# One inverse root a unit instead of two, the row variance's root on its own, new orders on all engines, and unread products in the ramp

## What was changed

- **One root a unit.** The sums of squares of both clocks, q and k, stand in one tile of 32 columns, and one chain of ten steps (0 to 9) serves them. Its input and two of its intermediates stand in the bank of the scores (`p_s`), the others in SBUF. The mask, which is the first product into `p_s`, therefore waits for the root, and the root for the centring of the scores before it. The mask's product is split in two of 64 output rows.
- **The row variance's root** is a chain of its own: six operations on 128x1 tiles, whose second and third factors are scalar operands.
- `rotated` has 4 buffers instead of 2.
- **Orders.** The loops of all four engines are new, and several helpers are cut in two (per half, per product) so that other work can stand between the parts.
- **Ramp.** Five groups of unread identity products (14, 8, 10, 5 and 5) stand in TensorE's order at the first three rounds of its loop. The second sequence's first rows are transposed ahead of the loop.

```diff
-        rotated = sb("rotated", [128, 2, 2, COLS])
+        rotated = sb("rotated", [128, RING_V, 2, COLS])
...
+            def mask(n):
+
+                wait(pe, W.centred, n)
+                wait(pe, W.root_step, STEPS * min(n // CPU + ROOTS_BEFORE[n % CPU], UNITS))
+                for p in range(2):
+                    mm(p_s[64 * p:64 * p + 64, :], ident_b[:, 64 * p:64 * p + 64], wmask[:, n // CPU % TPB, :],
+                       start=True, stop=False, skip_group_check=True)
...
+            spin(p_f, ident[:], 14)
+            first_rows(1)
+            for i in range(UNITS + 7):
+                if i == 2:
+                    spin(p_f, ident[:], 8)
...
-            def root(n, first, last):
...
+            def split_root(s, y, a, b, c, k):
+
+                if k == 1:
+                    return v.tensor_scalar(y.bitcast(I32), s.bitcast(I32), -0.5, MAGIC, ALU.mult, ALU.add)
+                if k == 2:
+                    return v.scalar_tensor_tensor(a, y, -0.5, s, ALU.mult, ALU.mult)
+                if k == 5:
+                    return v.tensor_tensor(a, y, s, ALU.mult)
+                if k in (3, 6):
+                    return v.tensor_tensor(b, a, y, ALU.mult)
+                if k == 7:
+                    return v.tensor_tensor(c, a, y, ALU.mult)
+                if k == 4:
+                    return v.scalar_tensor_tensor(y, b, 1.5, y, ALU.add, ALU.mult)
+                return v.scalar_tensor_tensor(b, b, -10.0 / 3.0, c, ALU.add, ALU.mult)
+
+            def root(u, first, last):
+
+                width = CPU * 2 * HPC
+                s, a, b = (p_s[:, 64 * k:64 * k + width] for k in range(3))
+                y, c, out_y = (one[:, u % 2, 0:width] for one in (root_t, root_c, root_y))
                 for k in range(first, last):
+                    wait(dve, W.root_step, STEPS * u + k - (k == 7))
                     if k == 0:
+                        wait(dve, W.centred, min(CPU * u + CENTRED_BEFORE, CLOCKS))
+                        wait(dve, W.ssq_q, CPU * u + CPU)
+                        wait(dve, W.ssq_k, CPU * u + CPU)
+                        ins = v.tensor_scalar(s, ssq[:, u % 2, 0:width], 1e-24, ROOT_SCALE, ALU.max, ALU.mult)
...
+            def row_root(u, first, last):
+
+                s, y, a, z, b, r = (one[:, u % 2, :] for one in (row_s, row_y, row_a, row_z, row_b, row_r))
+                for k in range(first, last):
+                    wait(dve, W.var_in, u + 1)
+                    wait(dve, W.row_step, ROW_STEPS * u + k - 1)
+                    if k == 1:
+                        ins = v.tensor_scalar(y.bitcast(I32), s.bitcast(I32), -0.5, MAGIC, ALU.mult, ALU.add)
+                    elif k == 2:
+                        ins = v.tensor_scalar(a, y, y, s, ALU.mult, ALU.mult)
+                    elif k == 3:
+                        ins = v.tensor_scalar(z, a, 3.0, y, ALU.subtract, ALU.mult)
+                    elif k == 4:
+                        ins = v.tensor_scalar(a, z, z, s, ALU.mult, ALU.mult)
+                    elif k == 5:
+                        ins = v.tensor_scalar(b, a, 40.0 / 3.0, a, ALU.subtract, ALU.mult)
+                    else:
+                        ins = v.tensor_scalar(r, b, 80.0, z, ALU.add, ALU.mult)
+                    ins.then_inc(W.row_step, 1)
...
+                for u in at(i, 1):
+                    root(u, 2, 3)
+                    rotate_cos(CPU * u + 1, 1)
+                    root(u, 3, 6)
+                for u in at(i, 4):
+                    gate(u, 0)
+                for u in at(i, 1):
+                    root(u, 7, 8)
+                    root(u, 6, 7)
+                for u in at(i, 4):
+                    gate(u, 1)
+                    gate(u, 2)
+                for u in at(i, 1):
+                    root(u, 8, STEPS)
...
             def norm(n, s):
-                wait(pool, root_step[n % CPU], ROOT * (n // CPU + 1))
+                u, h = divmod(n, CPU)
+                first = HPC * (2 * h + s)
+                wait(pool, W.root_step, STEPS * (u + 1))
```

More of the change, by code:

```diff
@@ L233, in shifted, with half @@
             return src[:, b, TILE * t:TILE * t + TILE]
[L235 to L239, removed]
+        def half(e, first, width):
+            return slice(64 * e, 64 * e + 64), slice(first + e, first + e + width)
         @block.sync
@@ L499, in hidden, with ffn_out @@
                 ins.then_inc(w1_done[c], 1)
[L501 to L510, removed]
+            def ffn_out(u, c):
+                w = FCH[c]
+                if c == 0:
+                    wait(pe, W.v_out, turns["v"])
+                    wait(pe, W.x_next, 2 * turns["out"])
+                    turns["out"] += 1
+                wait(pe, gate_done[c], u + 1)
+                ins = mm(p_v[:, 0:TILE], w2[0:w, (u // NT) % 2, c, :], hid[0:w, c, :],
+                         start=(c == 0), stop=(c == len(FCH) - 1))
+                if c == len(FCH) - 1:
+                    ins.then_inc(W.w2_done, 1)
             def finish(w):
@@ L520, in finish @@
                 wait(pe, W.fin_add, k)
-                for half, (rows, cols) in enumerate(halves(b, TILE * t, TILE)):
-                    wait(pe, W.fin_tr, 2 * k + half)
-                    first = 128 * k + 64 * half
+                for e in range(2):
+                    rows, cols = half(e, TILE * t, TILE)
+                    wait(pe, W.fin_tr, 2 * k + e)
+                    first = 128 * k + 64 * e
                     transpose(p_q[:, first:first + 64], X[rows, b, cols], ident[rows, rows]).then_inc(W.fin_tr, 1)
-            for i in range(UNITS + 12):
-                for u in at(i, 7):
-                    probs_transposed(CPU * u)
-                for u in at(i, 6):
-                    project_low(CPU * u + 1, 1)
[L531 to L540, removed]
+            spin(p_f, ident[:], 14)
@@ new lines, in _ @@
+            first_rows(1)
+            for i in range(UNITS + 7):
+                if i == 2:
+                    spin(p_f, ident[:], 8)
+                for u in at(i, 2):
+                    probs_transposed(CPU * u)
+                    mask(CPU * u + 1)
+                for u in last_units(i, 7):
+                    finish(u)
+                for u in at(i, 2):
+                    scores(CPU * u + 1)
+                for u in at(i, 1):
+                    project_high(CPU * u, 2)
+                for u in at(i, 3):
+                    centred_rows(u)
+                if i == 1:
+                    spin(p_f, ident[:], 10)
+                for u in at(i, 0):
+                    project_high(CPU * u, 1)
+                for u in at(i, 1):
+                    project_low(CPU * u, 2)
+                for u in at(i, 0):
+                    project_low(CPU * u, 1)
+                if i == 1:
+                    spin(p_f, ident[:], 5)
+                for u in at(i, 1):
+                    transposes(CPU * u, 1)
+                for u in at(i, 0):
+                    project_high(CPU * u, 0)
+                    project_low(CPU * u, 0)
+                for u in at(i, 1):
+                    transposes(CPU * u, 0)
+                    mask(CPU * u)
+                for u in at(i, 2):
+                    attend(CPU * u)
+                for u in at(i, 1):
+                    transposes(CPU * u + 1, 1)
+                if i == 0:
+                    spin(p_f, ident[:], 5)
+                for u in at(i, 0):
+                    project_high(CPU * u + 1, 1)
+                    project_low(CPU * u + 1, 1)
+                for u in at(i, 2):
+                    probs_transposed(CPU * u + 1)
+                for u in at(i, 1):
+                    scores(CPU * u)
@@ L541, in _ @@
                     project_high(CPU * u + 1, 2)
+                for u in at(i, 3):
+                    rows_back(u)
+                for u in at(i, 1):
                     project_low(CPU * u + 1, 2)
[L543 to L575, removed]
+                for u in at(i, 0):
                     project_high(CPU * u + 1, 0)
                     project_low(CPU * u + 1, 0)
-                for u in at(i, 7):
+                for u in at(i, 2):
+                    attend(CPU * u + 1)
@@ L579, in _ @@
+                for u in at(i, 3):
+                    hidden(u, 0)
+                    hidden(u, 1)
+                for u in at(i, 1):
+                    transposes(CPU * u + 1, 0)
+                for u in at(i, 3):
+                    hidden(u, 2)
+                for u in at(i, 2):
+                    out_projection(u, 0)
                     out_projection(u, 1)
[L580 to L583, removed]
+                for u in at(i, 3):
+                    ffn_out(u, 0)
+                    ffn_out(u, 1)
+                    ffn_out(u, 2)
@@ L686, in _ @@
             add_first_attention(1)
-            split_first_rows(0)
+            dve.wait_ge(W.x_first, 2)
+            for t in range(TPB):
+                split_rows(t)
             second_norm(1)
@@ L841, in _ @@
```

(94 more changed lines are left out.)

294 lines of the change are left out of this document (134 added, 160 removed).

## What the kernel has to compute

```python
def attn_layer(x, Wqkv, qs, ksc, Wo):          # 16 heads of 64, windows of 32
    q, k, v = split(x @ Wqkv)
    q = l2norm(q) * qs                         # one root for each row and head
    k = l2norm(k) * ksc                        # and again for k
    q = q * cos * scale + rotate_half(q) * sin * scale
    k = k * cos / scale + rotate_half(k) * sin / scale
    ...                                        # windowed scores, mask, softmax, times v
    return out @ Wo
def ffn_layer(x, g, bln, W1, b1, W2, b2):
    xn = (x - mu) / jnp.sqrt(var + 1e-05) * g + bln   # one root for each row
    a, gate = split(xn @ W1 + b1)
    return a * gelu(gate) @ W2 + b2
for i in range(6):
    x = attn_layer(shift_tokens(x), ...) + x
    x = ffn_layer(shift_tokens(x), ...) + x
```

## Where the time went without the edit

| what | value |
|---|---|
| time, median of 3 runs (lowest to highest) | 486.89 us (486.81 to 487.62) |
| span of the profiled execution, slowest core; the page gives no other time for it | 485.4 us (all cores: 482.9 to 485.4) |
| busy TensorE / VectorE / ScalarE / GpSimd | 92% / 89% / 82% / 67% |
| busy VectorE from 200 to 400 us | 189.0 us of 200 |
| granted TensorE clock, 0 to 30 us / 30 to 50 us / 50 to 460 us / after that | 1.00 / 0.91 / 1.00 / 0.85 |
| chain that ended last, by engine | TensorE 32%, VectorE 29%, GpSimd 17%, issue 13%, ScalarE 6% |

### Its profile

One profiled execution on the slowest core, in us unless ns is written; L12 is line 12 of the kernel. 1 busy time (PEld: TensorE's weight loads), 2 busy tenths in 40 slices (PEclk: granted clock), 3 DMA queues, 4 the chain that ended last, 5 costly groups with the idle time before them and its releaser, 6 DMA issues.

```text
span 485.4 us, 14593 instructions; the slowest of 8 cores (482.9 to 485.4 us)
## 1 busy us (share of the span) xinstructions
PE 448.8 (92%) x5158; PEld 367.6 (76%) x5158; DVE 432.7 (89%) x1238; ACT 399.4 (82%) x775; POOL 327.5 (67%) x299
## 2 busy tenths in 40 slices
PE   9847779999999999999999999999999999999975
PEld 7735668788788778778788778778878877878873
DVE  3789999999999999999999999999999999999744
ACT  3626769989899889999989999989899888888851
POOL 5467786885886875877876867867868775576300
PEclk9989999999999999999999999999999999999988
DMA  6632100271100360100351100450110410110100
GB/s 179 171 100 77 45 18 19 61 215 33 46 18 18 84 194 29 48 18 18 108 172 28 47 22 13 127 168 14 46 34 2 131 35 1 46 34 3 51 7 12
DMA packets 20403, 30.21 MB, mean 62 GB/s; under 512 B 2158, under 2 KB 12396, under 8 KB 19692
## 3 DMA queue, kind: packets, MB, share of 16 engines
q1 hardware_dynamic: 19532, 27.70, 19.5%
q10 hardware_dynamic: 800, 1.57, 1.2%
HBM read 18.00 MB, written 0.26 MB: 38 GB/s over the span
## 4 chain that ended last, share of the span: by engine, by line
PE 32%; DVE 29%; POOL 17%; issue 13%; ACT 6%; DMA 1%; DVEq 1%; SPq 0%; POOLq 0%; ACTq 0%
POOL rotated L1149 10%; POOL rotated L1137 6%; PE bank L451 5%; PE bank L421 5%; PE bank L380 4%; DVE turned L710 4%; DVE ssq L715 4%; DVE rotated L698 3%; PE bank L402 3%; PE bank L381 3%; PE bank L387 3%; DVE total L768 3%; ACT squares L968 2%; PE bank L433 2%; DVE hid L795 2%
## 5 line engine op out<-in xcount | busy, mean ns | idle before, releaser
L1149 POOL TENSOR_TENSOR rotated<-rotated,root_y 128x512 f32<-128x512 f32 x96 | 99.3, 1045 | 105.5 <-DVE root_y L612 101.7
L1137 POOL TENSOR_TENSOR rotated<-rotated,turned 128x512 f32<-128x512 f32 x96 | 123.1, 1283 | 0.7 <-DVE rotated L698 0.2
L968 ACT ACTIVATE squares<-bank 128x512 f32<-128x512 f32 x96 | 56.7, 594 | 26.9 <-PE bank L387 26.8
L380 PE MATMUL bank<-w_lo,xs_hi 128*128 128x512 f32 x144 | 65.9, 457 | 6.5 <-DVE rotated L698 5.6
L402 PE MATMUL bank<-ident,rotated 128*128 128x128 f32 x384 | 59.4, 280 | 10.0 <-POOL rotated L1149 9.9
L698 DVE TENSOR_TENSOR rotated<-bank,tab 128x512 f32<-128x512 f32 x96 | 65.6, 683 | 1.4 <-ACT squares L968 0.5
L890 ACT ACTIVATE pt<-bank 64x512 f32<-64x512 f32 x96 | 56.9, 592 | 11.2 <-PE bank L433 8.9
L710 DVE TENSOR_TENSOR turned<-bank,tab 128x512 f32<-128x512 f32 x96 | 63.3, 680 | 1.0 <-issue 0.5
L715 DVE TENSOR_REDUCE ssq<-squares 128x8 f32<-128x512 f32 x96 | 62.9, 676 | 0.0
L402 PEld LDWEIGHTS bank<-ident,rotated 128*128 128x128 f32 x384 | 42.9, 141 | 25.8 <-POOL rotated L1149 22.8
L451 PEld LDWEIGHTS bank<-pt,vring 128*64 128x64 f32 x1536 | 51.0, 137 | 14.2 <-issue 11.8
(11 more groups left out here) (116 smaller groups left out, 876.0 us busy)
## 6 DMA issues: line engine op xcount, KB each, us to landing
vring<-vring SPq DMA_DIRECT2D x48, 192.0 KB, 2.5
raw<-in_wqkv SPq DMA_DIRECT2D x5, 1536.0 KB, 8.6
wo<-in_wo SPq DMA_DIRECT2D x6, 512.0 KB, 6.2
w<-in_w SPq DMA_DIRECT2D x6, 341.0 KB
raw<-in_wqkv ACTq DMA_DIRECT2D x2, 768.0 KB, 9.1
vring<-vring SPq DMA_DIRECT2D x24, 64.0 KB, 2.3
qks<-in_qks SPq DMA_DIRECT2D x6, 128.0 KB, 3.3
w<-in_w SPq DMA_DIRECT2D x6, 128.0 KB
```

The costliest lines, as they stand in the source:

```text
L380: mm(dst[:], xh, w_lo[:, buf, cols], start=True, stop=False)
L1137: gp.tensor_tensor(x, x, turned[:, n % 2, s, :], ALU.add).then_inc((W.add_q, W.add_k)[s], 1)
L1149: gp.tensor_tensor(x, x, root_y[:, n % 2, HPC * s:HPC * s + HPC].unsqueeze(2).to_broadcast([128, HPC, DH]), ALU.mult).then_inc((W.norm_q, ...
```

## A guess before measuring

The prediction took VectorE's order, with the loop through it, as the bound. From 486.9 us it took 9 us for the steady units and 0.9 us for the last variance's root, giving 477 us, range 466 to 488 us.

## Measured

New time over old: 0.984, so faster.

The changed kernel takes 479.39 us (median of 4 runs, 479.07 to 480.11) against 487.17 us for the kernel before on the same chip (median of 4): a ratio of 0.984, 95% interval 0.983 to 0.986, so 7.8 us less. The difference lies well outside the interval, though it is under 2%. The profiled execution spans 478.2 us on its slowest core, against 485.4 us. All cores gain (482.9 to 485.4 us before, 475.5 to 478.2 after).

The account below looks back on a forecast made before the run.

Parts of the forecast that it names:

- VectorE, with the loop through it, bounds the kernel before: Steady part: VectorE, busy 94.5 of 100 us, 16.9 of 17.9 us a unit, taken as the bound.
- The rival: Steady loop: shared scores' bank and one root for both clocks add 0.2 us a unit, about 491 us; slower had chance 0.17.
- VectorE's order gets 0.6 to 0.7 us a unit shorter: Steady part: 18 root operations and gaps removed, sixteen added; 15 us over 23 units if VectorE alone bounds it.
- The rest of the loop takes back about a third: Steady part: ScalarE (91% busy) and TensorE take over, leaving about 0.4 us a unit, 9 us.
- The split mask costs at most 0.21 us a clock: TensorE, mask product in two halves: at most another 0.21 us a clock, if the halves do not overlap.
- The last variance's root gets 0.9 us shorter at the end: End of the kernel: this root on the path goes from 1.9 us to about 1.0 us with six short steps.
- The drain otherwise equal: End of the kernel, apart from the last variance's root: no term in the forecast's sum.
- The ramp comes out even: Ramp: products lifting the 0.91 clock gain at most 1 us; first root's wait for both clocks' squares costs about as much.

## Afterwards

### Why the forecast held, and which of its steps did not

**The main cause.** The kernel before was bound by VectorE's order. The change shortened that order by 1.47 us a unit, above all by putting independent work behind small steps that had stood back to back; 0.5 us of it reached the unit, 10.1 us over twenty units, and the drain gave some of that back, so that 487.17 us became 479.39. Leaving six of 18 root steps out of the kernel before, with all else as it was, took it from 488.06 to 470.52 us, and VectorE had waited 0.07 us in a unit of 17.9: VectorE was the bound. Putting the changed kernel's root steps back to back, with the same operations, took it from 479.39 to 512.65 us, slower than the kernel before; freeing those grouped steps of each other, in the same order, brought it to 484.96 us: 27.7 of the 33.3 us are gaps behind steps whose follower needs them. From its start to the next start such a step of 32 columns took 0.21 to 0.24 us, and about 0.1 us with an independent follower. What the new orders of the other engines and the four buffers of `rotated` gave by themselves was not tested.

**One root instead of two** did not pay by itself. From start to start, waits left out, the kernel before spent 3.50 us a unit on 18 steps in two chains, 16 of them dependent. One root and a row root of its own, back to back, spend 3.68 us; interleaved, 2.40 us. In durations the two forms are equal too, about 3.2 us a unit. What the new form may give is freedom to spread its steps; whether the old two chains could have been spread as well was not tried.

**Point by point.**

- *VectorE, with the loop through it, bounds the kernel before: right.* It had 0.07 us of waits a unit in 17.9 us.
- *The rival, that the shared bank and the one root lengthen the loop by 0.2 us a unit, to 491 us: did not come.* The unit got 0.5 us shorter. From 150 to 400 us the root waited only for its own last sum of squares, 0.2 us a unit, and the profile shows no wait of the mask on TensorE for the root. In a kernel whose steps are all back to back the unit did get longer, 19.0 us; with those steps freed of each other, in the same bank, it was 17.8 us.
- *VectorE's order gets 0.6 to 0.7 us a unit shorter: too little.* It got 1.47 us shorter. The term was built from mean durations and a guess at the gaps; the saving of a next operation that starts before a step has ended, about 0.1 us a step, was not in it. The root steps gave 1.11 us of it, 3.50 to 2.40 us. The row root's six steps were priced at 0.144 us each from an operation with immediates alone; the other five read one or two columns as scalar operands and took 0.20 to 0.27 us. The gaps hidden by other work were worth more than that error. Another 0.36 us came from operations that the forecast did not look at. Of this 0.26 us are the two halves of Y and of X, the rows after the attention's and after the feed-forward's addition: before they started at 265.21, 265.51, 265.87 and 266.25 us and the next operation at 266.64; after, with X's halves in the other order, at 241.72, 242.03, 242.24, 242.63 and 242.89 us. An operation that starts on the same partition as the one before it started 0.21 us (behind a half of Y) and 0.26 us (behind a half of X) later, before that one had ended; one that starts on another partition came 0.30 to 0.39 us later, after its end. Before, all four steps were of the second sort, after, two. The Trainium skill, page "VectorE: DVE Perf Modes", section "Two Vector instructions with no wait between them", says that an instruction whose operands start in another group of 32 partitions than those before it is held until all earlier ones have finished; these starts agree with it. The softmax's four reductions gave 0.23 us: before, three of them were followed at once by the operation that needs them, 0.72 us later (255.54 to 256.26 us), after, one; the others have independent work behind them, 0.60 us later (243.49 to 244.09 us). Other operations took 0.13 us of it back.
- *The rest of the loop takes back about a third: too little.* It took back 1.0 of 1.47 us, as a wait of 0.83 us for the exponents and 0.2 us for the last sum of squares. The two mis-sized terms nearly cancelled, which is luck: 0.4 us a unit was forecast and 0.5 us measured, 9 us over 23 units and 10.1 us over twenty. The forecast named ScalarE's and TensorE's load as the reason. It is a round trip instead, for most of it: X on VectorE, then two copies, a table load of 1.28 us and the exponents on ScalarE, then VectorE's total. With 0.8 and 1.6 us more on VectorE a unit, that wait stayed 0.83 us. In the traces it comes with ScalarE's new order: before, these exponents stood ahead of the copy of X, started before X was written, and VectorE's total did not wait for them. No run put them back.
- *The split mask costs at most 0.21 us a clock: right.* Its two halves took 0.24 us from their start to the next product's start (224.39 to 224.63 us), where the whole one took 0.31 us (254.03 to 254.34 us).
- *The last variance's root gets 0.9 us shorter at the end: wrong.* From the variance's operation to ScalarE's `f_x` it took 463.56 to 465.66 us, 2.10 us, where it had taken 474.37 to 476.33 us, 1.96 us. At the end there is no other work to hide behind, and three fewer steps are paid for by scalar operands. Lines of the chain after show the price of one, 0.28 us and about 0.1 us to the next (`DVEq` is the queue of VectorE, `row_a` one of the row root's steps):

```profile
464.01 0.28 DVE row_a L802
464.30 0.03 issue
464.32 0.02 DVEq L104
464.34 0.05 issue
464.39 0.22 DVE row_z L804
```

- *The drain otherwise equal (nothing was put into the sum for it): wrong.* From the 21st unit to the end it grew by 2.1 us on the slowest cores, and by 3.6 us by the medians of the eight cores. Four final additions now stand after everything, 1.18 us apart; with two of them moved ahead the kernel took 478.15 instead of 479.39 us. The granted clock was 0.67 from 460 us on, where it had been 0.85 on the slowest core before. From 460 to 475 us it was 0.64 to 0.84 on all eight cores after, and 1.00 on seven of the eight before. The last unit's twelve hidden products took 2.93 us instead of 2.60 on these two cores, but on the other cores before anything from 1.82 to 2.93 us. How the rest of the loss divides between the clock, the additions and the order of the last units was not settled.
- *The ramp comes out even: nearly, for wrong sizes.* On the slowest cores it grew by 0.85 us, by the medians of the eight cores it shrank by 0.9. The unread products are worth 3.6 us of the time (483.00 us without them), not 1 us. The granted clock of 0.91 from 30 to 50 us, on which the forecast put that 1 us, was the slowest core's alone; on the other seven it was 0.76 to 0.78 before. The rest of the change costs the ramp over 3 us: without the products the first normalised rows were written at 81.9 us against 78.6 before (medians; 82.82 against 78.61 on the slowest cores). That this is the root's wait for both clocks' squares was argued, not tested; the orders are new there as well.

The sum was 477 us and 479.4 us were measured. On the slowest cores the steady part gave 1.1 us more than forecast, and ramp and drain together took 2.95 us more, where 0.9 us less had been expected; by the medians of the eight cores the steady part gave 1.5 us more than forecast, and ramp and drain took 2.6 us more. So the total came out near the forecast because errors of opposite sign met, while the bound was rightly named.

### What to carry to other kernels

Cost a chain of small dependent operations by the distance between starts, not by mean durations, and look at what follows each step: here an independent operation behind a step was worth about 0.1 us where the step had 32 columns, and about 0.2 us where it had one and the follower read it as a scalar operand (1.77 us a unit back to back, 0.99 us spread). Before counting on a wait to swallow added work, ask whether the engine waited for is itself waiting for this one; then the wait travels along and swallows nothing. Look too at what a new order puts ahead of the awaited operation on that other engine. Cut the span on all cores, not on the slowest alone: here the slowest core's ramp and drain were not those of the others. Forecast ramp and drain on their own: both lack other work that hides gaps, and in both the granted clock fell here (0.66 to 0.84 in the ramp without the unread products, 0.67 at the end).

### What the runs showed of the hardware that had not been expected

- On VectorE, dependent small operations with a semaphore between them started 0.21 to 0.24 us apart (0.32 to 0.38 us where the follower read a column as a scalar operand, as from 464.01 to 464.39 us) and independent ones 0.1 us apart (seven in 0.78 us). About eleven such places a unit decided between 512.65 and 484.96 us. The Trainium skill, page "VectorE: DVE Perf Modes", section "The DRAIN you can't avoid", says that the next operation waits for the pipeline to empty unless it is one that is not held, which starts earlier, and that a semaphore after each of eight copies cost nothing extra, and its section "Rules for kernel authors" advises to minimize the count of operations, not of semaphores. The early start of independent operations agrees with the runs; that only the count matters does not, for these small operations: at an equal count the dependent steps cost 1.26 us a unit more, and the measurement decides.
- A VectorE operation on one column was no cheaper than one on 32 when a factor came as a scalar operand: 266 ns on average for two such factors and 204 to 214 ns for one, against 190 ns for 32 columns of two tensors. Two groups of the changed kernel's VectorE operations, from 150 to 400 us:

```profile
L759 DVE TENSOR_TENSOR bank<-bank,root_t 128x32 f32<-128x32 f32 x30 | 5.7, 190 | 0.0
...
L802 DVE TENSOR_SCALAR row_a<-row_y,row_s 128x1 f32<-128x1 f32 x14 | 3.7, 266 | 0.0
```

- 42 unread products of 128 columns in the waits of the ramp were worth 3.6 us, through a granted clock of 1.00 instead of 0.66 to 0.84 between 30 and 60 us.
